# The first softmax attention: the lead of the row maxima cut from 32 score units to 24

## What was changed

For the first attention (`l == 0`) only, the maxima run 24 units ahead of the exponentials instead of 32. Eight instead of 16 units of group 1 are made ahead of the first exponential; the main loop makes the maxima of unit `n * 16 + s + 24`, so they end with the first half of group 6 and no longer with group 5. Step `m` of group `n + 1` moves from behind the scores of quarter `t = 1` of group `n`, where it stood ahead of `weigh_values(n, 0)`, to the front of quarter `t = 2`, behind `weigh_values(n, 0)` and the rest of that quarter's steps. Its 16th column is now made at the end of quarter 1 of group `n`, immediately ahead of it; before, it was made at the end of group `n - 1`. The second attention is unchanged.

```diff
--- before.py
+++ after.py
@@ -202,8 +202,10 @@
             for t in range(NT):
 
                 steps = att[l].get((n, t), [])
+                if l == 0 and t == 2 and n + 1 < 2 * NG:
+                    order.append(("m", l, n + 1))
                 order += steps[0:1]
-                if t == 1 and n + 1 < 2 * NG:
+                if l and t == 1 and n + 1 < 2 * NG:
                     order.append(("m", l, n + 1))
                 order += steps[1:]
         order.append(("two banks",))
@@ -521,6 +523,10 @@
         def a_count(l, n, s):
 
             return l * NU * 16 + (n - 2 * l) * 16 + s
+
+        def ahead_of(l, n, s):
+
+            return divmod(n * 16 + s + (32 if l else 24), 16)
 
         def program(turn, only_head):
 
@@ -830,7 +836,7 @@
                                 if s in (3, 7, 11):
                                     step(*start[s // 4 + 1])
                             step("m", 0, 0)
-                            for s in range(16):
+                            for s in range(8):
                                 score_for_max(1, s)
                         else:
                             pe.wait_ge(mo_hd, 54)
@@ -838,16 +844,19 @@
                             pe.wait_ge(step_read[0], bank6_steps["attention", 1])
                         for n in range(NU):
                             for t in range(NT):
+                                if l == 0 and t == 2 and n + 1 < NU:
+                                    step("m", l, n + 1)
                                 for k in range(GRP):
-                                    if n + 2 < NU and k < 2:
-                                        score_for_max(n + 2, t * GRP + k)
+                                    later = ahead_of(l, n, t * GRP + k)
+                                    if later[0] < NU and k < 2:
+                                        score_for_max(*later)
                                     score_minus_max(n, t, k)
-                                    if n + 2 < NU and k >= 2:
-                                        score_for_max(n + 2, t * GRP + k)
+                                    if later[0] < NU and k >= 2:
+                                        score_for_max(*later)
                                     if k == 1:
                                         for st in att_steps[l].get((n, t), [])[0:1]:
                                             step(*st)
-                                if t == 1 and n + 1 < NU:
+                                if l and t == 1 and n + 1 < NU:
                                     step("m", l, n + 1)
                                 if t:
                                     weigh_values(n, t - 1)
@@ -1399,16 +1408,19 @@
                                 if s in (3, 7, 11):
                                     step(*start[s // 4 + 1])
                             step("m", 0, 0)
-                            maxima(1, range(16))
+                            maxima(1, range(8))
                         for n in range(NU):
                             for t in range(NT):
-                                if n + 2 < NU:
-                                    maxima(n + 2, range(NT * t, NT * t + 2))
+                                g, s = ahead_of(l, n, NT * t)
+                                if l == 0 and t == 2 and n + 1 < NU:
+                                    step("m", l, n + 1)
+                                if g < NU:
+                                    maxima(g, range(s, s + 2))
                                 for st in att_steps[l].get((n, t), [])[0:1]:
                                     step(*st)
-                                if n + 2 < NU:
-                                    maxima(n + 2, range(NT * t + 2, NT * t + NT))
-                                if t == 1 and n + 1 < NU:
+                                if g < NU:
+                                    maxima(g, range(s + 2, s + NT))
+                                if l and t == 1 and n + 1 < NU:
                                     step("m", l, n + 1)
                                 for st in att_steps[l].get((n, t), [])[1:]:
                                     step(*st)
```

## The computation

```python
q, k, v = qkv of x, rotary on q and k            # B, H=16, N=512, d=8
attn = jnp.einsum('bhqd,bhkd->bhqk', q, k) * d ** (-0.5)
attn = jax.nn.softmax(attn, axis=-1)             # exact: exp(s - max) / sum
out = jnp.einsum('bhqk,bhkd->bhqd', attn, v)
# then projection, mixture of experts, a second attention, two layers of local attention
```

## The kernel as it stood

| What | Value |
|---|---|
| Time, median of 3 runs (lowest to highest) | 3329.16 us (3318.12 to 3337.01) |
| The profiled execution: its time, its span | 3320.65 us, 3319.0 us |
| TensorE, VectorE, ScalarE busy | 84%, 53%, 48% of the span |
| Granted TensorE clock, whole span | 0.894 of full speed |
| One turn's first attention, 900 to 940 us: granted clock | 0.50, then 0.58 |
| The same, 940 to 1000 us: granted clock, VectorE busy in each 20 us | 1.00, 1.00, 0.83; 18.54, 18.63, 16.80 us |

### Its profile

One profiled execution on the slowest core, in us unless ns is written; L12 is line 12 of the kernel. 1 busy time (PEld: TensorE's weight loads), 2 busy tenths in 40 slices (PEclk: granted clock), 3 DMA queues, 4 the chain that ended last, 5 costly groups with the idle time before them and its releaser, 6 DMA issues. The chain is left out here.

```text
span 3319.0 us, 38577 instructions
## 1 busy us (share of the span) xinstructions
PE 2788.1 (84%) x13278; PEld 1236.4 (37%) x13278; DVE 1756.3 (53%) x3745; ACT 1588.5 (48%) x3414; POOL 426.5 (13%) x323
## 2 busy tenths in 40 slices
PE   2889988888688998888878998887887899889797
PEld 1224323545322432454522342254542243225454
DVE  1843574545393358454558246654547535745363
ACT  0452265646354326564626333655553622655464
POOL 0101001212010110212100110030301011003120
PEclk9779988999887998999969898999997899878898
DMA  5200110000110011000011110000002001100000
GB/s 190 53 20 23 49 40 1 1 1 1 53 40 20 23 49 40 1 1 1 4 50 40 33 58 25 16 1 1 1 7 76 25 28 49 35 6 1 1 1 29
DMA packets 67485, 90.55 MB, mean 27 GB/s; under 512 B 10976, under 2 KB 45792, under 8 KB 66848
## 3 DMA queue, kind: packets, MB, share of 16 engines
q1 hardware_dynamic: 67280, 87.93, 8.6%
HBM read 58.15 MB, written 28.97 MB: 26 GB/s over the span
## 5 line engine op out<-in xcount | busy, mean ns | idle before, releaser
L1109 ACT ACTIVATE stage_memory<-banks 128x512 f32<-128x512 f32 x1024 | 543.9, 600 | 416.4 <-PE banks L806 413.6
L1389 DVE TENSOR_REDUCE mx<-banks 128x1 f32<-128x512 f32 x896 | 560.2, 683 | 129.5 <-PE banks L793 127.0
L806 PE MATMUL banks<-stage_memory 51*128 51x512 bf16 x1024 | 358.8, 445 | 48.6 <-ACT stage_memory L1109 42.4
L822 PE MATMUL banks<-stage_memory 128*16 128x512 f32 x2048 | 328.1, 719 | 74.7 <-ACT stage_memory L1123 74.3
L793 PE MATMUL banks<-stage_memory 48*128 48x512 bf16 x896 | 337.4, 458 | 42.9 <-DMA stage_memory<-scr_parts 20.9
L1131 ACT ACTIVATE stage_memory<-banks 128x512 f32<-128x512 f32 (+1 forms) x216 | 128.1, 595 | 417.8 <-PE banks L878 417.3
L1430 DVE TENSOR_TENSOR stage_memory<-stage_memory,banks 128x512 f32<-128x512 f32 (+1 forms) x216 | 147.5, 686 | 323.8 <-PE banks L885 317.9
L912 PE MATMUL banks<-SH,fw 128*128 128x512 f32 x512 | 259.3, 634 | 7.7 <-DVE SH L1381 4.3
L1182 ACT ACTIVATE stage_memory<-banks,lm,st 128x192 f32<-128x192 f32 (+1 forms) x512 | 248.7, 510 | 27.0 <-DVE lm L1491 26.9
L1550 POOL TENSOR_TENSOR rs<-ve,mhalf 128x4 f32<-128x4 f32 x49 | 49.2, 1007 | 1630.6 <-DVE ve L1253 1630.6
L866 PE MATMUL banks<-stage_memory,mw 128*128 128x512 f32 (+1 forms) x432 | 228.3, 610 | 18.1 <-DVE stage_memory L1430 18.1
(11 more groups left out here) (194 smaller groups left out, 4231.1 us busy)
## 6 DMA issues: line engine op xcount, KB each, us to landing
stage_memory<-scr_parts SPq DMA_DIRECT2D x256, 96.0 KB, 2.7
stage_memory<-scr_comb SPq DMA_DIRECT2D x64, 256.0 KB, 3.6
scr_parts<-stage_memory SPq DMA_DIRECT2D x34, 384.0 KB, 2.6
scr_parts<-stage_memory SPq DMA_DIRECT2D x34, 256.0 KB, 2.9
mw<-in_moe_w SPq DMA_DIRECT2D x1, 4900.0 KB, 20.5
scr_parts<-stage_memory SPq DMA_DIRECT2D x34, 128.0 KB, 2.8
fw<-in_ffn_w SPq DMA_DIRECT2D x1, 4138.0 KB, 29.8
stage_memory<-m SPq DMA_DIRECT2D x192, 4.0 KB
```

The source lines that it names most:

```text
L806: mm(bank[(3, 4, 6)[v % 3]][:, :], kst[rows_k, n, pair, t * 128:(t + 1) * 128], qst[rows_k, n, pair, :], start=True, stop=True).then_inc(s ...
L822: r = mm(bank[5][32 * hh:32 * hh + 16, :], vaug[u][:, t, GRP * g + hh, :], pt[(v + k) % PTB], start=(t == 0), stop=(t == NT - 1))
L1109: fn(pt[v % PTB], bank[(3, 4, 6)[v % 3]][:, :], ACT.Exp, scale=float(DH) ** -0.5) \
L1389: nc.vector.tensor_reduce(mx[n % 2][:, c:c + 1], bank[i % 3][:, :], axis=AX.X, op=ALU.max).then_inc(a_mx, 1)
```

## A guess before measuring

The prediction took the first attention to be bound by VectorE once it runs. Its terms, -3.8 + 5.5 + 0.3 + 1.8 = +3.8 us a turn, gave +15 us in four; as part may vanish, it said 3342 us, range 3316 to 3358 us.

## Timing with the edit

The edit hardly moved the run time (+0.4%).

| What | Before | After |
|---|---|---|
| Median of 22 runs each (lowest to highest) | 3331.07 us (3308.32 to 3343.73) | 3342.52 us (3328.68 to 3365.34) |
| Ratio to the kernel before, 95% interval | | 1.004, 1.0022 to 1.0059 |
| Span of the profiled execution | 3319.0 us | 3351.7 us |
| The four first attentions of that execution together | 590.7 us | 595.2 us |

The change costs 11.5 us. The two profiled executions lie on opposite sides of their medians, so their spans differ by nearly three times as much (32.7 us), and the difference of the spans must not be read as the price of the change. What can be read are single stages at the same granted clock.

The account below looks back on a forecast made before the run.

Parts of the forecast that it names:

- The run-up loses eight maxima: Ahead of the first exponential, eight fewer maxima of 0.60 us each on VectorE save 4.8 us a turn.
- About 1 us of that comes back: Group 0's first quarter with its projections starts earlier in the half-clock stretch: 1 us back, 3.8 us net saving.
- 0.3 us more for group 0's step `m`: In group 0, the later step `m` was claimed to add 0.3 us a turn.
- Step `m` behind the weighing delays VectorE: In groups 1 to 5, VectorE takes its next maximum 1.1 us later: 5.5 us a turn.
- that term: In a middle group, VectorE starts the split about 0.5 us after TensorE's weighing ends, behind the transpose.
- the same 1.1 us: In group 5, step `m` behind the weighing was claimed to delay VectorE by 1.1 us, as in groups 1 to 4.
- Group 6 waits 1.8 us more for the row behind the gating: In group 6, the product waiting for the row waits another 1.3 us of maxima and 0.5 us of transpose.
- The wait of 2.01 us that the prediction started from: In group 6 before the change, TensorE's wait until 1027.82, taken as a product waiting for the row.
- The eight maxima moved into group 6: They return beside exponentials in group 6, where VectorE has room, at almost no cost.
- The sum forecast: Per turn of the first attention: -3.8 + 5.5 + 0.3 + 1.8 = +3.8 us; four turns, +15 us.
- The strongest way to the other side: TensorE limits many middle groups, which absorb the delay; only the 4.8 us a turn remain: 3310 us, no separate chance given.

## Looking back

### Why the prediction was right

The main cause of the 11.5 us (ratio 1.004, 1.0022 to 1.0059) is the later place of step `m`, the transpose and split of a group's 16 maxima. A turn's first attention is a run-up, up to the first exponential, and eight groups. The run-up got shorter by 4.9 us a turn, but this is paid back, and more. Step `m`, now behind the weighing of the values, holds VectorE for 1.0 us in each of groups 1 to 3 at full clock. Group 6 is 2.7 us longer, because the last two maxima and `m` stand behind the gating, a chain of about 5.3 us on VectorE. With the row put back to its old place and the shorter lead kept, the kernel's ratio fell to 0.9958 (0.9932 to 0.9983); with both the row put back and the gating put behind the last maxima, to 0.9859 (0.9803 to 0.9914). With the later row alone, at the old lead, it was 1.0041 (1.0004 to 1.0077). With the gating alone put behind the maxima it was 1.0003 (0.9967 to 1.004), an interval that overlaps with that of the change itself; what the gating costs is shown by group 6 and not by this ratio.

The prediction was 3342 us, 0.3% slower, and 3342.52 us were measured. Its steps, one by one:

- The run-up loses eight maxima of 0.60 us each, 4.8 us a turn. Right: 25.50 us became 20.59 us, 4.91 us less.
- About 1 us of that comes back, since group 0 with its projections starts while TensorE is still at half clock; 0.3 us more for group 0's step `m`. Right in sum: group 0 went from 17.64 to 18.45 us, 0.8 us against 1.3.
- Step `m` behind the weighing delays VectorE, which sets the pace, by 1.1 us in each of groups 1 to 5. Right for groups 1 to 3 at full clock, 1.01 us each (11.63 to 12.64, 12.21 to 13.22, 12.04 to 13.05); VectorE is idle 1.55 us ahead of the split. The split began 0.25 us behind the weighing and not 0.5: that term was read from a stretch at half clock. At a clock of 0.87 to 0.88 the delay was less, 0.73 us in group 3 and 0.51 us in group 4.
- In group 5 the same 1.1 us was wrong both ways. At like clock (0.81) the group took only 0.2 us more, 17.78 against 17.97 us. But the clock itself was not alike. In the three traces with the row early (the kernel before, and the two with the row put back) group 5 ran at 1.00, in 14.7 us, in six of twelve turns; in the five traces with the row late, whatever the lead and the gating, in none of twenty. TensorE's wait ahead of the weighing there is 2.20 us with the row late and was 1.28 us before the change. Over the four turns of the profiled executions the group took 2.1 us a turn more.
- Group 6 waits 1.8 us more for the row behind the gating. Right in kind, under-sized: 18.10 became 20.82 us, 2.7 us. TensorE idles 3.19 us ahead of the transpose and ScalarE runs dry for 5.56 us. With the gating behind the maxima the group took 17.8 to 18.1 us at clocks of 0.66 to 0.72. The wait of 2.01 us that the prediction started from was not one of a score product for the row, but one of four transposes until VectorE had read the row from its bank.
- The eight maxima moved into group 6 cost almost nothing there. Right: with the gating out of their way, group 6 took no longer than before the change, at like clock.

The sum forecast was +3.8 us a turn; the groups at like clock give +2.35 us and the timed runs +2.9 us (11.5 / 4). At like clock the errors of groups 5 and 6 nearly cancel. As the turns ran, the profiled attentions differ by only 4.5 us in all, and a second trace of the changed kernel by 3.4 us; the rest of the program took 28 and 40 us more in these two traces, at a lower clock, while two traces of another kernel lay 28 us apart there. So how much of the 11.5 us lies in the first attention is not settled. That the median came within 1 us is luck beside an interval of 7 to 20 us.

The strongest way to the other side was that the middle groups would absorb the delay and leave only the saving, 3310 us. They do absorb part of it where TensorE is at a lower clock, but not at full clock.

What the prediction did not have is that these waits seem to act through TensorE's clock too. With the row in its old place and the gating behind the maxima, the clock stood at 1.00 through the last two groups in three turns of four. They took 27.3 to 27.8 us there instead of 34.6 to 38.8, although they held more TensorE work (138 matmuls against 129 before the change). The kernel gained 1.4%, where the waits taken by their length had let me expect 0.4 to 1.0%. Its mean clock was 0.9033 beside 0.8888 for the kernel before, worth an estimated 38 of the 45 us between the medians at the 2.6 us for each 0.001 by which runs of one kernel differ. With the row put back alone, the clock (0.8938 beside 0.8874) is worth an estimated 17 us, more than the whole gain of 8.1 us. Group 6 ran at 1.00 in four of the twelve turns with the gating behind the maxima and in none of the twenty without. That the removed waits keep the clock up is the plainest reading; it was not tried by an idle time put in alone, and is not shown.

### What to carry to other kernels

When a run-up is cut, ask what each step then waits for, not only how much room is left: a step that needs the last result of a pipeline belongs into a wait that is there anyway. Here the transpose fits into the 1.2 to 1.6 us in which TensorE waits for an evacuation, and costs 1.0 us a group at full clock behind it, because the engine that sets the pace must wait for it. Before a lead is shortened, look for the longest chain on the same in-order engine, such as the gating of 5.3 us here, and move it away from the steps that have just lost their slack.

### What the runs showed of the hardware

The granted clock alternates within one stage. Middle groups with one wait of 1.2 to 1.4 us on TensorE ran at 1.00 in one turn and at 0.87 in another (12.04 and 13.27 us for group 3 before the change), and group 6, with its longer waits, at 0.67 to 0.73 in the kernel before and in the change alike. The 0.87 is a mean over the stretch: the clock itself has the two levels 1.2 and 2.4 GHz, and the projections show them, 2.07 us for two products at the lower one and 1.12 us at the higher.

The Trainium skill tells on its page "TensorE: Matmul & The Clock Gate", section "A second HAM failure mode: psum-queue depth-cycling", of a kernel that cycles through PSUM banks: TensorE is idle for moments between its groups of matmuls, often enough to make the clock swing between the two levels, and this costs throughput although the median matmul runs at the higher one. These traces agree in the swing and its price: with the early row and the gating moved back the last two groups took 27.3 us at 1.00, in the kernel before 34.6 us at 0.73 and 0.78. That idle times of TensorE were the reason is not shown apart by any run here.

Runs of one kernel differ mostly by this clock: the changed kernel's slowest and fastest runs, 3365.34 us at a mean clock of 0.883 and 3328.68 us at 0.897, lie 2.6 us apart for each 0.001 of it (36.66 / 14). A single pair of traces can therefore differ by more than a change costs.
